# Router tail and gate sign on GpSimd, and expert 1's weights rounded by ScalarE

### What is the reference?

```python
ga = (2 * (ga >= 0) - 1) * jnp.maximum(jnp.abs(ga), 0.25)
gb = (2 * (gb >= 0) - 1) * jnp.maximum(jnp.abs(gb), 0.25)
h = _layernorm(x) * (1 + ca) + sa
x = x + ga * attention(h, k, v)          # softmax(h k^T * scale) v, 512 keys
h = _layernorm(x) * (1 + cb) + sb
# 8 experts, D=128, H=512; the router keeps the two largest logits of a token
logits = xf @ Wr + br
weights = softmax(where(logits >= second_largest, logits, -inf))
hid = gelu(einsum('td,edh->eth', xf, W1) + b1)
out = einsum('etd,te->td', einsum('eth,ehd->etd', hid, W2) + b2, weights)
x = x + gb * out
```

### Which lines change?

The rounding of expert 1's weights moves from VectorE to ScalarE, in two halves: the first behind the last exponentials, the second behind the gelu table's load, which itself moves behind the last two copies of transposed probabilities. The sign and floor of gb move from VectorE to GpSimd, ahead of its weight splits. Of the router, everything behind the tanh except the two reciprocals moves to GpSimd; the three-operand forms become single steps and the sum over eight experts becomes three additions. ScalarE's tanh moves ahead of expert 1's second half, VectorE's `rest_units(1, 0)` moves behind the logits' work, and TensorE's `turn_gates` moves ahead of expert 0's second down projection.

```diff
@@ -248,10 +250,24 @@
 
 
                 def split_w(e, part):
-                    pool.wait_ge(s["w_hi_dve"], e + 1)
+                    if e == 0:
+                        pool.wait_ge(s["w_hi_dve"], 1)
+                    else:
+                        pool.wait_ge(s["w_hi_one"], part + 1)
                     pool.wait_ge(w_in[e], 16)
                     c = slice(part * H, (part + 1) * H)
                     pool.tensor_tensor(wlo[:, e, c], wraw[:, e, c], whi[:, e, c].bitcast(F32), ALU.subtract).then_inc(s["w_lo_pool"], 1)
+
+                pool.wait_ge(s["mod2_copied"], 1)
+                pool.tensor_scalar(gsgn[:, 0:1], mod[:, GB:GB + 1], 0.0, 2.0, ALU.is_ge, ALU.mult).then_inc(s["mod2_step"], 1)
+                pool.wait_ge(s["mod2_step"], 1)
+                pool.tensor_scalar(gsgn[:, 0:1], gsgn[:, 0:1], -1.0, None, ALU.add).then_inc(s["mod2_step"], 1)
+                pool.wait_ge(s["mod2_step"], 2)
+                pool.tensor_tensor(gsgn[:, 1:2], gsgn[:, 0:1], mod[:, GB:GB + 1], ALU.mult).then_inc(s["mod2_step"], 1)
+                pool.wait_ge(s["mod2_step"], 3)
+                pool.tensor_scalar(gsgn[:, 1:2], gsgn[:, 1:2], 0.25, None, ALU.max).then_inc(s["mod2_step"], 1)
+                pool.wait_ge(s["mod2_step"], 4)
+                pool.tensor_tensor(mod[:, GB:GB + 1], gsgn[:, 0:1], gsgn[:, 1:2], ALU.mult).then_inc(s["gb_ready"], 1)
 
                 split_w(0, 0)
                 split_w(1, 0)
@@ -261,6 +277,25 @@
                 root(1, 1)
                 pool.wait_ge(s["xhat2"], 2)
                 split_w(1, 1)
+
+                pool.wait_ge(s["th_ready"], 1)
+                pool.tensor_scalar(den[:, :, :], th[:, :, :], -1.0, 1.0, ALU.mult, ALU.add).then_inc(s["den_ready"], 1)
+                pool.tensor_scalar(num[:, :, :], th[:, :, :], 1.0, None, ALU.add).then_inc(s["num_ready"], 1)
+                pool.wait_ge(s["num_ready"], 1)
+                pool.wait_ge(s["keep_ready"], 1)
+                pool.tensor_tensor(ex[:, :, :], num[:, :, :], keep[:, :, :], ALU.mult).then_inc(s["ex_ready"], 1)
+                pool.wait_ge(s["rden_ready"], 1)
+                pool.wait_ge(s["ex_ready"], 1)
+                pool.tensor_tensor(em[:, :, :], ex[:, :, :], rden[:, :, :], ALU.mult).then_inc(s["em_ready"], 1)
+                pool.wait_ge(s["em_ready"], 1)
+                pool.tensor_tensor(pair[:, :, :], em[:, :, 0:E // 2], em[:, :, E // 2:E], ALU.add).then_inc(s["esum_step"], 1)
+                pool.wait_ge(s["esum_step"], 1)
+                pool.tensor_tensor(pair[:, :, 0:2], pair[:, :, 0:2], pair[:, :, 2:4], ALU.add).then_inc(s["esum_step"], 1)
+                pool.wait_ge(s["esum_step"], 2)
+                pool.tensor_tensor(esum[:, :], pair[:, :, 0], pair[:, :, 1], ALU.add).then_inc(s["esum_ready"], 1)
+                pool.wait_ge(s["einv_ready"], 1)
+                pool.tensor_tensor(wgt[:, :, :], em[:, :, :], einv[:, :].unsqueeze(2).to_broadcast([P, TT, E]),
+                                   ALU.mult).then_inc(s["wgt_ready"], 1)
 
             @block.tensor
             def _(pe):
@@ -425,8 +460,8 @@
                 up(1, 1)
                 down(0, ps_o[0], half(0), part=0)
                 up(2)
+                turn_gates()
                 down(0, ps_o[0], half(1), part=1).then_inc(s["o_ready"], 1)
-                turn_gates()
                 for h in range(2):
                     mm = down(1, ps_o[1], half(h), part=h)
                 mm.then_inc(s["o_ready"], 1)
@@ -457,6 +492,11 @@
                 act.activation(sil[:, 0:1], c_col, ACT.Exp, scale=-1.0).then_inc(s["cexp"], 1)
 
 
+                def hi_w_part(e, part):
+                    act.wait_ge(w_in[e], 16)
+                    c = slice(part * H, (part + 1) * H)
+                    act.activation(whi[:, e, c], wraw[:, e, c], ACT.Copy).then_inc(s["w_hi_one"], 1)
+
                 def hi_w(e):
                     act.wait_ge(w_in[e], 16)
                     act.activation(whi[:, e, :], wraw[:, e, :], ACT.Copy).then_inc(s["w_hi_act"], 1)
@@ -485,9 +525,11 @@
                 exps(2)
                 probs_T(1)
                 exps(3)
-                table(ACT.Gelu, 1)
+                hi_w_part(1, 0)
                 probs_T(2)
                 probs_T(3)
+                table(ACT.Gelu, 1)
+                hi_w_part(1, 1)
 
                 def input2_T(h):
                     act.wait_ge(s["h2_ps"], h + 1)
@@ -512,7 +554,7 @@
 
                 def scale_last_gates():
                     act.wait_ge(gbc_in[E - 1], 16)
-                    act.wait_ge(s["mod2_ready"], 2)
+                    act.wait_ge(s["gb_ready"], 1)
                     act.activation(gbc[:, E - 1, :], gbc[:, E - 1, :], ACT.Copy, scale=mod[:, GB:GB + 1]).then_inc(s["gbc_ready"], 1)
 
                 input2_T(0)
@@ -522,11 +564,14 @@
                     gelu(0, j, 0)
                 input2_T(1)
                 gelu(0, HC - 1, 0)
-                for e, h in EARLY_ORDER[1:]:
-                    for j in range(HC):
-                        gelu(e, j, h)
+                for j in range(HC):
+                    gelu(1, j, 0)
+                for j in range(HC):
+                    gelu(0, j, 1)
                 act.wait_ge(s["dlt_ready"], 1)
                 act.activation(th[:, :, :], dlt[:, :, :], ACT.Tanh, scale=0.5).then_inc(s["th_ready"], 1)
+                for j in range(HC):
+                    gelu(1, j, 1)
                 gelu(2, 0)
                 gelu(2, 1)
                 hi_w(3)
@@ -623,12 +668,8 @@
                     dve.wait_ge(s["scores_ready"], t + 1)
                     dve.tensor_reduce(nmax[:, t:t + 1], ps_s[t][:, :], AX_X, ALU.max, negate=True).then_inc(s["nmax_ready"], 1)
 
-                def hi_w(e):
-                    dve.wait_ge(w_in[e], 16)
-                    dve.tensor_copy(whi[:, e, :], wraw[:, e, :]).then_inc(s["w_hi_dve"], 1)
-
                 maxima(0)
-                dve.tensor_copy(gsgn[:, 1:2], ps_mod2[:, GB:GB + 1]).then_inc(s["mod2_copied"], 1)
+                dve.tensor_copy(mod[:, GB:GB + 1], ps_mod2[:, GB:GB + 1]).then_inc(s["mod2_copied"], 1)
                 dve.wait_ge(s["ga_step"], 2)
                 dve.tensor_scalar(ga[:, 2, :], ga[:, 2, :], 0.25, None, ALU.max).then_inc(s["ga_step"], 1)
                 maxima(1)
@@ -640,9 +681,9 @@
                 dve.wait_ge(late_in, 16)
                 dve.tensor_tensor(vg[:, :, :], v_sb, ga[:, 0, :].unsqueeze(1).to_broadcast([P, KC, D]),
                                   ALU.mult).then_inc(s["vg_ready"], 1)
-                hi_w(0)
+                dve.wait_ge(w_in[0], 16)
+                dve.tensor_copy(whi[:, 0, :], wraw[:, 0, :]).then_inc(s["w_hi_dve"], 1)
                 maxima(3)
-                hi_w(1)
 
 
                 def inverses(h):
@@ -745,7 +786,6 @@
                 round_units(0, 0)
                 rest_units(0, 0)
                 round_units(1, 0)
-                rest_units(1, 0)
 
                 dve.wait_ge(s["log_ps"], 2)
                 dve.tensor_tensor(lg[:, :, :], ps_x[:, 0:TT * E].rearrange("p (t e) -> p t e", e=E),
@@ -759,37 +799,14 @@
                                   ALU.subtract).then_inc(s["dlt_ready"], 1)
                 dve.tensor_tensor(keep[:, :, :], lg[:, :, :], top[:, :, 1:2].to_broadcast([P, TT, E]),
                                   ALU.is_ge).then_inc(s["keep_ready"], 1)
-                dve.wait_ge(s["mod2_copied"], 1)
-                dve.tensor_scalar(gsgn[:, 0:1], gsgn[:, 1:2], 0.0, 2.0, ALU.is_ge, ALU.mult).then_inc(s["mod2_step"], 1)
-                round_units(0, 1)
-                dve.wait_ge(s["mod2_step"], 1)
-                dve.scalar_tensor_tensor(out=gsgn[:, 1:2], in0=gsgn[:, 0:1], scalar=-1.0, in1=gsgn[:, 1:2],
-                                         op0=ALU.add, op1=ALU.mult).then_inc(s["mod2_step"], 1)
-                rest_units(0, 1)
-                dve.wait_ge(s["mod2_step"], 2)
-                dve.tensor_scalar(gsgn[:, 1:2], gsgn[:, 1:2], 0.25, None, ALU.max).then_inc(s["mod2_step"], 1)
-                dve.wait_ge(s["th_ready"], 1)
-                dve.tensor_scalar(den[:, :, :], th[:, :, :], -1.0, 1.0, ALU.mult, ALU.add).then_inc(s["den_ready"], 1)
-                dve.wait_ge(s["keep_ready"], 1)
-                dve.scalar_tensor_tensor(out=ex[:, :, :], in0=th[:, :, :], scalar=1.0, in1=keep[:, :, :],
-                                         op0=ALU.add, op1=ALU.mult).then_inc(s["ex_ready"], 1)
+                rest_units(1, 0)
                 dve.wait_ge(s["den_ready"], 1)
                 dve.reciprocal(rden[:, :, :], den[:, :, :]).then_inc(s["rden_ready"], 1)
-                dve.wait_ge(s["ex_ready"], 1)
-                dve.wait_ge(s["rden_ready"], 1)
-                dve.tensor_tensor(em[:, :, :], ex[:, :, :], rden[:, :, :], ALU.mult).then_inc(s["em_ready"], 1)
-                round_units(1, 1)
-                dve.wait_ge(s["mod2_step"], 3)
```

(21 more changed lines are left out.)

### What did one profiled run look like?

One profiled execution on the slowest core, in us unless ns is written; L12 is line 12 of the kernel. 1 busy time (PEld: TensorE's weight loads), 2 busy tenths in 40 slices (PEclk: granted clock), 3 DMA queues, 4 the chain that ended last, 5 costly groups with the idle time before them and its releaser, 6 DMA issues.

```text
span 78.0 us, 1486 instructions; the slowest of 8 cores (77.5 to 78.0 us)
## 1 busy us (share of the span) xinstructions
PE 65.7 (84%) x375; PEld 55.0 (70%) x375; DVE 59.6 (76%) x132; ACT 51.1 (66%) x83; POOL 9.3 (12%) x16
## 2 busy tenths in 40 slices
PE   0985999994886799999987999999999999989300
PEld 0974845794774699989976888788787888859200
DVE  0078588997587289898999287699599999779870
ACT  2510528987074859719899999999999999970000
POOL 3025200165474400000000000000000000000000
PEclk9999999999999999999999999999999999999996
DMA  0898999999600000000001599930000000000003
GB/s 0 209 190 224 308 305 300 359 347 311 244 21 0 4 0 0 0 0 8 4 8 59 146 309 153 275 133 0 8 0 0 0 0 4 0 0 0 0 0 135
DMA packets 3479, 7.93 MB, mean 102 GB/s; under 512 B 392, under 2 KB 904, under 8 KB 3472
## 3 DMA queue, kind: packets, MB, share of 16 engines
q1 hardware_dynamic: 3328, 7.58, 33.6%
q10 hardware_dynamic: 144, 0.26, 0.9%
HBM read 7.57 MB, written 0.28 MB: 101 GB/s over the span
## 4 chain that ended last, share of the span: by engine, by line
PE 53%; DVE 17%; issue 11%; DMA 7%; ACT 5%; DVEq 2%; SPq 1%; POOL 1%; ACTq 0%; POOLq 0%
PE ps L372 10%; PE ps L376 9%; PE ps L373 9%; DMA k_sb<-k 7%; PE ps L407 6%; PE ps L408 6%; PE ps L409 6%; PE ps L306 4%; ACT gel L504 3%; DVE whi L628 2%; DVE acc L735 2%; DVE x_sb L656 2%; DVE splo L723 2%; PE ps L273 1%; ACT sphi L511 1%
## 5 line engine op out<-in xcount | busy, mean ns | idle before, releaser
L504 ACT ACTIVATE gel<-ps,late_sb 128x512 f32<-128x512 f32 (+1 forms) x40 | 21.3, 601 | 4.3 <-PE ps L376 2.5
L723 DVE TENSOR_TENSOR splo<-gel,sphi 128x1024 fp32r<-128x1024 f32 x16 | 19.6, 1222 | 5.1 <-ACT sphi L511 4.9
L372 PE MATMUL ps<-h2hi,wlo 128*128 128x512 f32 (+1 forms) x40 | 14.3, 364 | 1.8 <-ACT gel L504 0.9
L407 PE MATMUL ps<-sphi,wlo 128*128 128x256 f32 (+1 forms) x44 | 14.9, 338 | 0.4 <-DVE msk L729 0.4
L408 PE MATMUL ps<-splo,whi 128*128 128x256 f32 (+1 forms) x44 | 14.6, 332 | 0.0
L409 PE MATMUL ps<-sphi,whi 128*128 128x256 f32 (+1 forms) x44 | 14.6, 331 | 0.0
L511 ACT ACTIVATE sphi<-gel 128x1024 fp32r<-128x1024 f32 x12 | 12.7, 1062 | 1.9 <-PE ps L409 0.3
L373 PE MATMUL ps<-h2hi,whi 128*128 128x512 f32 (+1 forms) x40 | 13.7, 349 | 0.0
L376 PE MATMUL ps<-h2lo,whi 128*128 128x512 f32 (+1 forms) x40 | 13.1, 351 | 0.3 <-DVE h2lo L689 0.3
L372 PEld LDWEIGHTS ps<-h2hi,wlo 128*128 128x128 f32 x40 | 7.5, 188 | 3.6 <-issue 2.6
L407 PEld LDWEIGHTS ps<-sphi,wlo 128*128 128x128 f32 x44 | 8.3, 189 | 1.9 <-issue 1.0
(11 more groups left out here) (101 smaller groups left out, 77.7 us busy)
## 6 DMA issues: line engine op xcount, KB each, us to landing
wraw<-w SPq DMA_DIRECT2D x8, 512.0 KB, 11.8
gbc<-gates SPq DMA_DIRECT2D x8, 256.0 KB, 6.9
late_sb<-late SPq DMA_DIRECT2D x1, 284.0 KB, 6.4
x_sb<-x ACTq DMA_DIRECT2D x1, 256.0 KB, 3.4
k_sb<-k SPq DMA_DIRECT2D x1, 256.0 KB, 5.4
late_sb<-late SPq DMA_DIRECT2D x1, 256.0 KB, 5.7
out<-outT SPq DMA_DIRECT2D x2, 128.0 KB, 2.0
wm_first_sb<-wm_first SPq DMA_DIRECT2D x1, 128.0 KB, 4.5
```

The source lines that it names most:

```text
L372: pe.matmul(ps_u[j][:, c], wlo[:, e, tile(j)], h2hi[:, c], start=True, stop=False)
L407: pe.matmul(to[:, c], lo, sphi[:, e % 2, j, c], start=(j == 0), stop=False)
L504: act.activation(gel[:, e % 2, j, c], ps_u[j][:, c], ACT.Gelu, bias=b1c[:, n:n + 1]).then_inc(s["gel_ready"], 1)
L723: dve.tensor_tensor(split_part(splo, e, part), split_part(gel, e, part), split_part(sphi, e, part).bitcast(F32), ALU.subtract).then_inc(s[ ...
```

### What were the times without the change?

| what | value |
|---|---|
| median of 3 runs | 79.99 us (79.9 to 79.99) |
| profiled execution, its own time | 79.57 us |
| span of that execution on its slowest core | 78.0 us |
| busy PE / DVE / ACT / POOL | 65.7 / 59.6 / 51.1 / 9.3 us |

### What did the forecast say?

VectorE's waits bound attention, with GpSimd the limit there after the change; ScalarE bounds from about 37 us. About 0.2 us (0.85 - 0.55 - 0.1) plus 0.25 gives 0.45: 79.99 - 0.45, about 79.5 us, range 79.0 to 80.1.

### Did it help?

The kernel now needs 2.4% more time.

| | before | after |
|---|---|---|
| median | 79.94 us (4 runs, 79.65 to 79.99) | 83.08 us (4 runs, 81.22 to 84.17) |
| ratio after / before | | 1.0236, 95% interval 1.0185 to 1.0288 |

The account below looks back on a forecast made before the run.

Parts of the forecast that it names:

- The residuals come about 1.0 us sooner and the second half of the kernel starts 0.85 us sooner.: Attention: rounding (1.50 us) leaves VectorE, residuals about 1.0 us sooner; GpSimd then limits, second half starts 0.85 us sooner.
- The gelu table fits before the rounded input.: ScalarE, end of attention: the gelu table (1.28 us) behind the last copies should just fit before the rounded input.
- TensorE waits an estimated 0.1 us, ahead of the projection, for the weights from GpSimd.: TensorE, before expert 0's down projection: gates' transposes wait an estimated 0.1 us for GpSimd's weights, taken off the 0.85.
- The transposes cost 0.55 us ahead of the projection.: TensorE: gates' transposes (row 0.60 us) now precede expert 0's down projection; 0.55 us is taken off the 0.85.
- Taking the small steps off VectorE lets expert 3's low weights come sooner, 0.25 us.: Expert 3: low weights sooner, TensorE's 0.71 us wait shrinks, ScalarE's gelu starts straight behind the copy; 0.25 us gained.
- The way to a slower end that was named: Router: seven GpSimd steps at half a microsecond each, weights 0.8 us late, down projection slips: 80.3 us; slower chance 0.16.

### Why was the prediction wrong?

A time of 79.5 us was forecast, 0.45 us less than before; the ratio makes it about 81.8 us (79.94 x 1.0236). The direction was wrong.

The main cause: on TensorE the transposes of the gate weights were moved ahead of expert 0's second down projection, while these weights come from a chain of router steps that GpSimd now does and finishes only 1.60 us after TensorE is ready for them. The projection, and behind it ScalarE, which sets the pace from there on, wait 1.60 us and the 0.60 us of the transposes as well. With the transposes alone put back behind the projection the kernel took 79.71 us, as much as before (0.9986, 0.9964 to 1.0009); with the steps behind the router's tanh alone put back on VectorE it took 80.05 us (1.001, 0.9979 to 1.004) and TensorE waited 0.34 us.

So the whole loss needs both parts, and is more than their sum. In the traces, from VectorE's fourth maximum in attention to the output's first half (median of the cores), the kernel before takes 59.83 us, and the kernel with only the attention part of the change (expert 1's weights rounded by ScalarE, the gelu table behind the last copies) 59.41. Against the latter, the kernel with the transposes put back, whose weights are still late, is 0.39 us later; the one with the steps put back on VectorE, whose transposes still stand ahead, 0.56; the changed kernel, with both, 1.78. The smaller parts that these three have in common (the sign of gb on GpSimd, the new places of the tanh and of one VectorE remainder) were not timed alone.

- *The residuals come about 1.0 us sooner and the second half of the kernel starts 0.85 us sooner.* The mechanism was right, the size too large. Counted from the fourth maximum, the first two residuals came 1.43 and 1.12 us sooner, but the root of the layernorm behind them on GpSimd only 0.75: it waits for VectorE's variance, and that ended at 18.49 us, just behind GpSimd's split (18.47). The low part of the experts' input came 0.71 us sooner in its first half of tokens and 0.40 us in its second. With the attention part alone those two were 0.74 and 0.44, the output came 0.42 us sooner in the trace, and the kernel took 79.13 us, 1.0% less (0.5 to 1.5). Of the 0.3 us lost between the two halves the trace shows the place: ahead of its rounding of the input's second half ScalarE stood idle 0.70 us instead of 0.38. What ended that wait so late was not found.
- *The gelu table fits before the rounded input.* It did: ScalarE was through with the table and the second half of expert 1's weights before the input's transposes were, and waited 0.42 us for them.
- *TensorE waits an estimated 0.1 us, ahead of the projection, for the weights from GpSimd.* This is the step that failed: 1.60 us were measured. The estimate has no row behind it, and it leaves out that VectorE's operations held GpSimd's small steps up here. Of the eight, four started inside a large VectorE operation and ended 0.08 to 0.11 us behind it: 0.83, 0.62, 1.20 and 0.57 us. With three large VectorE operations moved behind the router's second reciprocal, the first three took 0.22, 0.25 and 0.25 us, and the fourth, which still met a VectorE operation, 1.10. Those four waits sum to about 2.2 us over 0.25 us each, and the three additions, each behind a hand-over, and a reciprocal on VectorE behind them followed in series.
- *The transposes cost 0.55 us ahead of the projection.* Their row has 0.60, and with a wait ahead of them that is what they added. With the steps on VectorE the projection started 0.96 us later than with the transposes behind it (21.19 against 20.23 us from the fourth maximum): a wait of 0.34 us and the transposes. That is more than the 0.43 us by which the attention part alone brought ScalarE's first rounding of expert 2 forward, and the kernel was no faster than before.
- *Taking the small steps off VectorE lets expert 3's low weights come sooner, 0.25 us.* Expert 3's first gelu indeed no longer waits for them in the changed kernel (4.76 us behind expert 2's first rounding instead of 5.05), but only because that rounding is late itself. Where it was on time, with the transposes put back, the low weights were hardly sooner than before (26.02 against 26.10 us from the fourth maximum) and TensorE waited 0.93 us for them: VectorE idled 0.18 us for GpSimd's first step and 1.37 us for its sum, about as much as the 1.51 us that the rows of the nine steps it was relieved of (five of the router, four of gb's sign) had summed to.
- The way to a slower end that was named, weights 0.8 us late and 80.3 us, was the right one. It was priced as a general half microsecond a step; the weights were twice as late as that.

The Trainium skill, "SBUF — State Buffer", section "SBUF: two separate sides", says that GpSimd shares a pair of ports with VectorE under an exclusive lock, which counts for VectorE's operations with two inputs in SBUF or in a mode of two ports: whichever instruction gets it first keeps it to its end, and the other is blocked. The trace agrees, with em, a router step of 32 elements, at 1.20 us beside a remainder with two inputs and 0.25 us without one.

A sign of it stood in the trace of the kernel before. In the timeline of its slowest core, VectorE's rounding of expert 0's weights takes 0.69 us, and the same rounding of expert 1's, which starts at 15.61 us, inside GpSimd's split, 1.50:

```profile
14.40 0.69 DVE L628 CAST whi<-wraw 128x1024 fp32r<-128x1024 f32 x1
...
15.29 1.27 POOL L254 TENSOR_TENSOR wlo<-wraw,whi 128x512 fp32r<-128x512 f32 x1 [7.10 <-DVE whi L628]
```

The trace has the output 1.36 us later than before, the ratio says 1.5 to 2.3 us. Two runs stand behind the ratio: one of 81.22 us, with all cores within 0.6 us of each other, is 1.3 us above the 79.94 us before, close to the trace; in the other, of 82.31 us, one core was 1.1 us behind the next. The slowest core sets the time, and the first input landed between 4.18 and 5.43 us after the start on the cores of the profiled execution after, between 4.20 and 4.85 before. With the steps back on VectorE it landed between 4.04 and 5.25, and that execution took 79.96 us, so such a spread is not the change's alone. What held the late cores back stays open.

### What carries over to other kernels?

A chain of tiny operations moved to an idle engine is priced by what runs beside each link, not by the links: look at which large operations of the other engine it will meet, and add up what is left of them. An operation that is moved ahead of work in an engine's order is safe only if its input is early; moving it up and making its input later, in one change, costs more than the two apart: here 1.78 us together, 0.39 and 0.56 alone. Where a change has several parts, the part that acts in a stage of its own is worth timing alone: here it was 1% faster by itself.

### What did the runs show of the hardware that was not expected?

- A GpSimd operation over 32 elements per partition took 0.22 to 0.31 us with no large VectorE operation beside it, and 0.57 to 1.20 us beside VectorE's operations over 1024 elements, behind which it ended by 0.08 to 0.11 us. This held for roundings (one input) and remainders (two inputs) alike.
- It showed the other way too: VectorE's variance of two columns, 0.17 us before, took 0.53 us in the changed kernel, where it started at 17.96 us inside GpSimd's split of 17.20 to 18.47 and ended at 18.49. A rounding of 1024 elements per partition took 1.50 us instead of 0.69 in the kernel before, where it started inside a split.
